# Who rounds the output weights, and the order of work around it, in an attention and feed-forward block

### What is the reference?

```
mod = silu(c) @ wmod                      # six vectors of 512: sa, ca, ga, sb, cb, gb
h = layernorm(x) * (1 + ca) + sa          # x: 1024 x 512
q, k, v = h @ wq, h @ wk, h @ wv          # 32 query heads, 8 key/value heads, 128 wide
q, k = rope(q), rope(k)
att = softmax(causal(q k^T / sqrt(128)))
x = x + ga * ((att v) @ wo)               # wo: 4096 x 512
h = layernorm(x) * (1 + cb) + sb
dense = h @ W.T + b                       # 512 x 512
# per token a softmax router picks one of the ranks r = 8, 16, 32, 64:
low = (h @ A[:r].T) @ B[:, :r].T
x = x + gb * (dense + low)
```

### Which lines change?

GpSimd writes `wo_hi` itself, right behind its multiplication with the gate, and a semaphore of its own tells VectorE; ScalarE's four copies in a group are gone. On ScalarE, head 2's exponential of tile 7 now stands ahead of the rounding of the next head's query. On VectorE, the fourth head's masked tile 4 stands ahead of the last turn of small tiles. In the tail, the transposes of W 2 stand ahead of the last head's first weighted sum and those of W 3 ahead of the scores of tile 7, with ScalarE's and VectorE's parts moved likewise. The low-rank product takes two matmuls instead of three: the kept ranks' hi and lo parts lie below one another in 128 rows and meet B's hi part, which ScalarE writes twice.

```
@@ Numbers.tail (the same order on TensorE: weight_transposes(2) ahead of weighted(3, 0), (3) ahead of scores(3, 7))
         self.job(("W", 1, 0), g)
+        self.job(("W", 2, 0), g)
         self.job(("pva", 3, 0), g)
         self.banks(3, 4, g)
         self.step("s", (3, 6), g)
-        self.job(("W", 2, 0), g)
@@ low_rank
-                for n, (a, b) in enumerate(((tm_hi(s), fb_hi), (tm_hi(s), fb_lo), (tm_lo(s), fb_hi))):
-                    mm = nc.tensor.matmul(S[:, s, :], a, b, start=False, stop=(n == 2))
-                mm.then_inc(f_full, 1)
+                nc.tensor.matmul(S[:, s, :], tm_hi(s), fb_lo, start=False, stop=False)
+                nc.tensor.matmul(S[:, s, :], tm_stack(s), fb_twice, start=False, stop=True).then_inc(f_full, 1)
@@ ScalarE, back
-                if h == 1:
-                    split_hi(("wo", 0), at)
-                if h == 2:
-                    split_hi(("wo", 1), at)
                 exp(h, 6, at)
                 transposed_hi(h, 5, at)
                 if h == 2:
                     early_hi(h, at)
-                    split_hi(("wo", 2), at)
+                    exp(h, 7, at)
                 rotated_hi(("q", ((h + 1) % R, 0)), at, int(last))
...
-                exp(h, 7, at)
+                if h != 2:
+                    exp(h, 7, at)
...
-                if last:
-                    split_hi(("wo", 3), at)
@@ ScalarE, tail
             transposed_hi(3, 4, G7)
-            split_hi(("wo", 3), G7)
+            weight_hi(("W", 2), fw_hi[:, 2, :])
             exp(3, 6, G7)
             output_hi(3, 0, G7)
-            weight_hi(("W", 2), fw_hi[:, 2, :])
             transposed_hi(3, 5, G7)
...
+            act.wait_ge(a_full, N.value("a", ("B", 0), G7))
+            nc.scalar.activation(h_hi[MAX_R:2 * MAX_R, 2, D:T], ACC[0:MAX_R, N.slot("a", ("B", 0), G7), :], ACT.Copy)
@@ VectorE, front
-                turn(h, at, 0, 1, 2, 3)
+                turn(h, at, 0, 1, 2)
                 tail = head_number(h, at) == LAST
-                if h:
+                if h == R - 1:
+                    masked(h, 4, at)
+                turn(h, at, 3)
+                if h in (1, 2):
                     masked(h, 4, at)
@@ VectorE, tail
             transposed_lo(3, 4, G7)
+            weight_lo(("W", 2), 3, fw_hi[:, 2, :], fw_lo[:, 2, :])
+            inverse(3, 6, G7)
             split_lo(("wo", 3), G7)
             output_lo(3, 0, G7)
-            inverse(3, 6, G7)
-            weight_lo(("W", 2), 3, fw_hi[:, 2, :], fw_lo[:, 2, :])
             transposed_lo(3, 5, G7)
+            weight_lo(("W", 3), 4, fw_hi[:, 3, :], fw_lo[:, 3, :])
             masked(3, 7, G7)
-            weight_lo(("W", 3), 4, fw_hi[:, 3, :], fw_lo[:, 3, :])
@@ GpSimd, scale_wo
                 nc.gpsimd.tensor_tensor(stage[:, s, :], stage[:, s, :], ga_b[:], ALU.mult).then_inc(wo_scaled, 1)
+                n = rounded_number(("wo", r), at)
+                pool.wait_ge(wo_scaled, n)
+                need(pool, a_full, N.value("a", ("wo", NT - 1), at, -1))
+                nc.gpsimd.tensor_copy(wo_hi[:, r, :], stage[:, s, :]).then_inc(wo_rounded, 1)
```

More of the change, by code:

```diff
@@ L357, in adaln_block @@
         r_sin, r_sum, r_hi, r_lo = sem("r_sin"), sem("r_sum"), sem("r_hi"), sem("r_lo")
-        w_hi, w_lo, wo_scaled = sem("w_hi"), sem("w_lo"), sem("wo_scaled")
+        w_hi, w_lo, wo_scaled, wo_rounded = sem("w_hi"), sem("w_lo"), sem("wo_scaled"), sem("wo_rounded")
         vec = sem("vec")
@@ L464, in w_number, with rounded_number @@
             return base if at.turn is None else base + at.turn * W_PER
+        def rounded_number(what, at, ahead=0):
+            g = at.g + ahead
+            if what[0] == "wo":
+                return g * R + what[1] + 1
+            if what[0] == "q" and what[1]:
+                return 3 + 6 * g + what[1]
+            return 6 * g + [("k", 0), ("q", 0), ("v", 0)].index(what) + 1 if not g else 6 * g + W_LATE.index(what) + 1
         def w_slot(what, at, ahead=0):
@@ L482, in adaln_block @@
         fb_hi, fb_lo = h_hi[0:MAX_R, 2, D:T], h_lo[0:MAX_R, 2, D:T]
+        fb_twice = h_hi[:, 2, D:T]
+        tm_stack = lambda s: h_hi[:, 3, D + P * s:D + P * (s + 1)]
         tm_hi = lambda s: h_hi[0:MAX_R, 3, D + P * s:D + P * (s + 1)]
-        tm_lo = lambda s: h_lo[0:MAX_R, 3, D + P * s:D + P * (s + 1)]
+        tm_lo = lambda s: h_hi[MAX_R:2 * MAX_R, 3, D + P * s:D + P * (s + 1)]
         fw_in = trig[:].rearrange("p a (b n) -> p (a b) n", b=2)
@@ L853, in _ @@
             transposes(3, 4, G7)
+            weight_transposes(2)
             weighted(3, 0, G7)
-            weight_transposes(2)
             transposes(3, 5, G7)
+            weight_transposes(3)
             scores(3, 7, G7)
-            weight_transposes(3)
             pe.wait_ge(f_low_in, 16 * 3)
@@ L1001, in split_hi @@
                 s = w_slot(what, at, ahead)
[L1002 to L1012, removed]
+                act.wait_ge(stage_in[s], stage_count(what, at, ahead))
+                last_use = (("q", (r - 1 if r else R - 1, 1)), ahead if r else ahead - 1)
                 need(act, a_full, N.value("a", last_use[0], at, last_use[1]))
-                dst = {"q": wq_hi, "k": wk_hi, "v": wv_hi}.get(kind)
-                dst = wo_hi[:, r, :] if kind == "wo" else dst[:].rearrange("p k n -> p (k n)")
+                dst = {"q": wq_hi, "k": wk_hi, "v": wv_hi}[kind][:].rearrange("p k n -> p (k n)")
                 nc.scalar.activation(dst, stage[:, s, :], ACT.Copy).then_inc(w_hi, 1)
@@ L1080, in back @@
                     fill(h, 5, at, slice(0, 1))
-                exp(h, 7, at)
+                if h != 2:
+                    exp(h, 7, at)
+                if last:
+                    fill(h, 5, at, slice(1, 2))
                 if h in (0, 3):
@@ L1085, in back @@
                     transposed_hi(h, 6, at)
-                fill(h, 5, at, slice(1 if last else 0, None))
+                fill(h, 5, at, slice(2 if last else 0, None))
                 if last:
@@ L1357, in split_lo @@
                 s = w_slot(what, at, ahead)
-                dve.wait_ge(w_hi, w_number(what, at, ahead))
+                dve.wait_ge(wo_rounded if kind == "wo" else w_hi, rounded_number(what, at, ahead))
                 hi, lo = {"q": (wq_hi, wq_lo), "k": (wk_hi, wk_lo), "v": (wv_hi, wv_lo), "wo": (wo_hi, wo_lo)}[kind]
```

### What did one profiled run look like?

The page is one execution under the profiler, slowest core; times in us unless marked ns, Lnnn a source line. Parts: engine busy times, 40 slices in busy tenths (PEclk is TensorE's granted clock), DMA queues, the critical chain, the costliest instruction groups (busy, mean ns, idle before and its releaser), DMA issues.

```text
span 1051.8 us, 16408 instructions
## 1 busy us (share of the span) xinstructions
PE 1029.1 (98%) x5330; PEld 852.7 (81%) x5330; DVE 777.3 (74%) x1862; ACT 633.8 (60%) x1322; POOL 527.5 (50%) x505
## 2 busy tenths in 40 slices
PE   6999999999999999999999999999999999999998
PEld 3678888888888888888888888888888888888776
DVE  5778875788668875688758876688758875788566
ACT  5567763587447764478447764487546764478433
POOL 4536562466336663366425653365535653465233
PEclk9999999999999999999999999999999999999999
DMA  8363323223402323122302233133312233023001
GB/s 304 88 222 97 106 60 81 65 77 91 110 1 72 115 76 80 59 83 91 98 14 71 91 101 80 37 94 92 82 38 71 81 99 92 23 94 86 1 22 60
DMA packets 98284, 86.90 MB, mean 83 GB/s; under 512 B 39380, under 2 KB 84052, under 8 KB 98072
## 3 DMA queue, kind: packets, MB, share of 16 engines
q1 hardware_dynamic: 97384, 85.75, 27.6%
q10 hardware_dynamic: 816, 0.10, 0.1%
HBM read 59.23 MB, written 26.61 MB: 82 GB/s over the span
## 4 chain that ended last, share of the span: by engine, by line
PE 67%; DVE 10%; ACT 8%; issue 7%; POOL 6%; DMA 1%; SPq 0%; POOLq 0%; DVEq 0%; ACTq 0%
PE accumulators L722 17%; PE accumulators L707 15%; PE scores L632 11%; PE accumulators L684 11%; PE transposed L645 6%; ACT p_large L949 3%; POOL p_small L1668 3%; DVE pb_lo L1284 2%; PE scores L912 2%; POOL p_large L1668 2%; DVE p_small L1268 2%; ACT qr L984 2%; PE accumulators L745 1%; POOL qc L1685 1%; ACT pb_hi L958 1%
## 5 line engine op out<-in xcount | busy, mean ns | idle before, releaser
L1668 POOL TENSOR_SCALAR p_large<-p_large,rowinv 128x640 f32<-128x640 f32 (+3 forms) x128 | 127.4, 995 | 184.7 <-DVE rowinv L1273 184.7
L1677 POOL TENSOR_TENSOR qr<-qr,trig 128x512 f32<-128x512 f32 x80 | 111.8, 1397 | 197.0 <-ACT qr L984 197.0
L958 ACT ACTIVATE pb_hi<-transposed 128x512 fp32r<-128x512 f32 (+3 forms) x256 | 117.6, 498 | 134.8 <-PE transposed L645 134.4
L949 ACT ACTIVATE p_large<-p_large,negmax 128x640 f32<-128x640 f32 (+3 forms) x128 | 126.5, 988 | 85.3 <-DVE negmax L1268 83.2
L1284 DVE TENSOR_TENSOR pb_lo<-transposed,pb_hi 128x512 fp32r<-128x512 f32 (+3 forms) x256 | 140.0, 568 | 48.3 <-ACT pb_hi L958 47.5
L1668 POOL TENSOR_SCALAR p_small<-p_small,rowinv 128x128 f32<-128x128 f32 (+3 forms) x128 | 96.5, 770 | 80.7 <-DVE rowinv L1273 80.7
L1268 DVE CUSTOM_DVE_ANT_0 p_large<-scores,mask 128x640 f32<-128x640 f32 (+3 forms) x128 | 128.8, 1015 | 10.7 <-PE scores L632 5.8
L632 PE MATMUL scores<-k_hi,q_hi 128*128 128x512 f32 (+2 forms) x352 | 135.3, 384 | 0.0
L632 PE MATMUL scores<-k_hi,q_lo 128*128 128x512 f32 (+2 forms) x352 | 122.8, 349 | 0.0
L632 PE MATMUL scores<-k_lo,q_hi 128*128 128x512 f32 (+2 forms) x352 | 122.1, 347 | 0.0
L645 PE MATMUL transposed<-ident,p_large 128*128 128x128 f32 x832 | 113.4, 274 | 5.5 <-POOL p_large L1668 4.7
(11 more groups left out here) (193 smaller groups left out, 2257.4 us busy)
## 6 DMA issues: line engine op xcount, KB each, us to landing
p_rows<-turned SPq DMA_DIRECT2D x31, 640.0 KB, 3.1
pa_lo<-p_rows SPq DMA_DIRECT2D x124, 160.0 KB, 3.1
stage<-in_L_attn_wq_dram SPq DMA_DIRECT2D x32, 256.0 KB, 2.8
stage<-in_L_attn_wo_dram SPq DMA_DIRECT2D x32, 256.0 KB, 3.0
v_rows<-vt SPq DMA_DIRECT2D x32, 128.0 KB, 2.7
v_lo<-v_rows SPq DMA_DIRECT2D x32, 128.0 KB, 3.1
y<-in_L_wmod_dram SPq DMA_DIRECT2D x4, 512.0 KB, 6.6
stage<-in_L_attn_wk_dram SPq DMA_DIRECT2D x8, 256.0 KB, 2.7
```

Source lines behind the costliest of these rows:

```text
L949: nc.scalar.activation(row(i), row(i), ACT.Exp, bias=negmax[:, i:i + 1], scale=-1.0, accum_out=rowsum[:, i:i + 1]).then_inc(s_exp, 1)
L958: nc.scalar.activation(pt_of(i, part, True), src, ACT.Copy).then_inc(t_hi, 1)
L1668: nc.gpsimd.tensor_scalar(row(i), row(i), rowinv[:, i:i + 1], 1.0, ALU.mult, ALU.mult).then_inc(s_norm, 1)
L1677: nc.gpsimd.tensor_tensor(qr[:, s, :], qr[:, s, :], trig[:, 1, half * HALF:(half + 1) * HALF], ALU.mult).then_inc(r_sin, 1)
```

### How long did it take before?

| | |
|---|---|
| median of 3 runs | 1053.05 us (1050.92 to 1054.93) |
| profiled execution, its own time | 1053.54 us |
| span in the profile | 1051.8 us, granted clock 0.997 |
| TensorE matmul (PE) busy | 1029.1 us, 98% |
| VectorE (DVE) busy | 777.3 us, 74% |
| ScalarE (ACT) busy | 633.8 us, 60% |
| GpSimd (POOL) busy | 527.5 us, 50% |
| chain that ended last | PE 67%, DVE 10%, ACT 8%, issue 7%, POOL 6% |

### What was predicted before the run?

The prediction took TensorE, busy 98% of the span, as the bound. It summed 4 us (heads 2 and 3), 3.5 (tail) and 2 (low-rank product) to 9.5, from 1053.05 to about 1043.5 us, range 1038.5 to 1048.5.

### What happened to the run time?

New time over old: 0.9955, so close to no change.

The changed kernel took 1047.37 us (median of 8 runs, 1047.22 to 1049.21), the kernel before 1051.99 us in the same comparison (median of 8, 1050.92 to 1054.98). The ratio is 0.9955, with a 95% interval of 0.9943 to 0.9967. The change made the kernel faster, by about half of the 9.5 us that the prediction summed: 0.45% less, with an interval that reaches from 0.33 to 0.57%.

The account below looks back on a forecast made before the run.

Parts of the forecast that it names:

- TensorE sets the pace: Whole kernel: TensorE's matmuls are busy 98% of the span, so other engines' work counts only where a transpose or projection waits.
- GpSimd has room for the casts: Mid-kernel: 32 ScalarE copies go to GpSimd, up to 0.81 us each, fit its idle time and should delay nothing.
- The earlier exponential of head 2's tile 7: Head 2: with ScalarE's freed time it removes about 0.3 us of the 0.56 us wait before tile 7, in 8 groups.
- its way to the slow side: Query rounded behind tile 7's exponential, slower GpSimd: scores wait about 1 us in 8 groups, 1056 us; slower by over 0.5%: 0.03.
- The masked tile 4 ahead of the last turn: Fourth head: removes about 0.5 us of the 0.82 us wait for tile 4's normalisation, in 7 groups.
- The tail's transposes earlier: Tail: earlier transposes of W 2 and W 3 remove 2.1 + 1.7 = 3.8 us, of which 3.5 counted.
- the 2.1 us of idle time: Tail: TensorE's wait of 2.06 us for the weights' remainder, expected to go.
- the 1.7 us of slow matmuls: Tail: four matmuls behind the wait, and the next four, each some 0.9 us over what four take elsewhere; expected to go.
- The low-rank product, 2 us: One matmul of three, about 0.25 us, saved in 8 tiles, one of them hidden behind VectorE: 2 us.
- some drift: Heads 2 and 3: an unsized deduction from the gains of the earlier exponential and masked tile, leaving 4 us together.

### Why was the prediction right about the direction and about twice too large?

The measured outcome is 1051.99 to 1047.37 us, 4.6 us less. Its main cause is the order of work on ScalarE in the last head of each group. The kernel gains because ScalarE swaps the halves of the next group's query before it rounds the turned tiles (1.16 us); with that order alone put back the last heads of the groups took 3.1 us more, and the kernel 1051.65 us against 1052.33 for the kernel before beside it. The new order in the tail is worth another 1.55 us. The kernel gains only half of what was forecast because the other reordering on ScalarE, in head 2, lost 3.9 us in the profile.

The forecast time of 1043.5 us was 3.9 us too low, inside the stated range. But the drop is 0.45%, and of the three outcomes the prediction gave 0.82 to more than 0.5% and only 0.15 to this one, within 0.5%; the interval of 0.33 to 0.57% does not exclude the other.

- **TensorE sets the pace, and GpSimd has room for the casts: right.** The casts took 0.61 us as a rule, and with the rounding given back to ScalarE (head 2's exponential late in both kernels compared) the kernel took 1044.98 us against 1045.43 us. The move that names the change is worth nothing either way: neither engine's queue decides a wait of TensorE at those places.
- **The earlier exponential of head 2's tile 7 gives 0.3 us in each of 8 groups: wrong, and this is the step that failed.** It cost 0.49 us in each, 3.89 us in all. The sum took ScalarE's time as freed and left out two things that the trace of before shows: the exponential cannot start before VectorE has masked the tile, where ScalarE idled 1.07 us in the changed kernel, and VectorE computes the reciprocal for this tile behind the next query's remainder. So the wait for the normalised tile stayed (0.54 us, 0.56 before), and the query for head 3 came later, which made head 3's first scores wait 0.48 us. The prediction did name this wait as its way to the slow side and priced it at 1 us a group; it belonged in the sum, at half that price. With the exponential put back behind the query, head 2 fell from 22.12 to 21.66 us in one group and the kernel took 1045.43 us.
- **The masked tile 4 ahead of the last turn removes about 0.5 us of its wait in 7 groups: the mechanism right, the size too large.** The wait for this tile went from 0.82 to about 0.5 us where head 3 starts on time, 0.33 us a group. In the changed kernel putting the mask back costs only 0.13 us a group (1048.50 us in all), since the late start of head 3 already hides most of that wait.
- **The swap in head 3: missing from the sum.** The prediction did not mention it. Before, the value projection waited 0.55 us in 7 groups for an accumulator bank; the early swap removes this, and putting the swap back lengthens head 3 by 3.12 us in all. The kernel then took 1051.65 us, outside the stated range; that the time came out inside it is luck.
- **The tail's transposes earlier, 3.5 us: right for the executions compared, half of it not dependable.** The last stretch fell by 3.12 us. With the old order back it grew by 1.55 us only (1049.98 us for the kernel), because the clock stayed full there behind the same idle time. So of the 3.5 us, the 2.1 us of idle time were nearly right at 1.55, and the 1.7 us of slow matmuls are not there in every execution.
- **The low-rank product, 2 us: wrong.** With three matmuls again the last stretch took the same 95.55 us. The saved 0.26 us a tile is real in the three steady steps, while output projections fill TensorE. In the last tiles TensorE ended the chain before, as the prediction took it, but only as long as it had three matmuls: with one less VectorE's router bounds them, two of its operations took 1.25 us instead of 0.23 beside additions on GpSimd, and the steps between these tiles grew by 0.25 to 0.33 us. The sum multiplied a saving by all tiles and did not ask which engine comes next there. Its seven tiles of 0.25 us are 1.75 us besides, not 2.

The terms of the sum against the profile, cut at each head's first scores matmul: head 2, -2.4 expected and +3.9 found; head 3, -3.5 expected and -6.0 found; tail with the low-rank product, -5.5 expected and -3.1 found. From the first two the prediction had taken 1.9 us off as "some drift", for which it gave no reason. The cuts add up to -5.2 us, and a shorter start of 1.1 us, which varies between executions of the same code, makes the profile's -6.3; the medians say -4.6. Without the half clock, which the granted clocks on record allow in some executions only, the cuts give -3.7 us, and the lowest times on either side differ by 3.70 us (1050.92 and 1047.22). With head 2 as forecast the cuts would have added up to -11.5 us, against -11.4 before the drift was taken off: the two other errors, the swap that was missing and the low-rank product that gave nothing, nearly cancel.

### What carries over to other kernels?

When an instruction is moved forward in a fixed queue, price both sides: whether its own input is there by then, whether the consumer's queue can use it earlier, and what the instruction that it overtook was feeding. Cutting the trace at a marker that recurs (the first matmul of each head) shows gains and losses of a few tenths of a microsecond that a whole-kernel time hides, and here it showed that a faster kernel contained a slower part. A saving on the busiest engine counts only as far as no other engine's path is as long; ask for the last tiles apart from the steady ones, and there for the engine that comes next.

### What did the runs show of the hardware that was not expected?

The same idle time of TensorE had two outcomes. Behind 2.1 us of idle time the granted clock was 0.53 for 3.4 us (the lower level, 1.2 GHz) in the kernel before, and 1.00 (the upper, 2.4 GHz) in the variant with the tail's old order. The Trainium skill, "TensorE: Matmul & The Clock Gate", section "What's actually happening", names these two levels and says that the chip's watch on activity runs free of the kernel, so that where a change of clock falls varies from run to run. The two traces agree with that; a forecast should count the idle time and treat the half clock as a chance.

VectorE and GpSimd slow each other. GpSimd's cast took 0.61 us as a rule and 1.62 us where it met VectorE's subtraction of the turned tiles, and VectorE's operation on 4 elements a row took 1.25 us beside a GpSimd addition and 0.23 us without one. The row of the cast and of what it met, in the changed kernel:

```profile
498.36 1.68 DVE L1301 TENSOR_TENSOR pa_lo<-pa_lo,pa_hi 128x1152 fp32r<-128x1152 f32 x1
498.88 1.62 POOL L1700 CAST wo_hi<-stage 128x512 fp32r<-128x512 f32 x1
```

The Trainium skill, "GPSIMD Engine Reference", section "Key points", says that GpSimd shares its SBUF interfaces with VectorE and contends with VectorE instructions that have two SBUF inputs. The subtraction here is one, and took 1.68 us against its median of 1.36 us; beside the other six slow casts it took 1.44 to 1.46 us. So moving work from ScalarE to GpSimd moves it next to VectorE; at this place it was off TensorE's path, and with the rounding back on ScalarE the kernel was no faster beyond the noise (1044.98 against 1045.43 us).
